# Keys, queries and values of three batches from split halves, and another order of work where attention hands over to the experts

## What was changed

- For batches 1 to 3, x and the weights of queries, keys and values are split into high and low fp32r halves (on GpSimd). A 'qk' or 'v' job is then six fp32r matmuls (three terms for each of two chunks) in place of two f32 ones. Batch 0 stays as it was.
- x arrives in halves of 512 tokens in a staging buffer that is shared with the stores of the plain output; the high part of x lies in the buffer that later takes the attention's output. Some constants share space with the residual's buffers. The 'v' jobs of batches 2 and 3 are some steps later.
- The fold of the router's weights multiplies both halves of the value weights: twice as many matmuls.
- At the handover the gates are computed ahead of the wait for the slot counts; the low parts of the first expert's weights are computed in the experts' block; its five row tiles are transposed into five PSUM places, with the high part on ScalarE and the low part on VectorE, as those of the other experts.

```diff
-            put(s0 + (36, 37, 41, 42, 43, 45, 49, 50)[i], ("v", b + 1, i))
+            put(s0 + ((41, 42, 43, 44, 45, 49, 50, 52) if b else (36, 37, 41, 42, 43, 45, 49, 50))[i], ("v", b + 1, i))
...
+        SPLIT_X = (14, 22)
...
+        def x_parts(b):
+            return aTs[b % 2][:].bitcast(F32R), x_lo
...
                 if grp % GROUPS == 0 and b < BATCH - 1:
-                    sp.wait_ge(s_full, number["qk", 2 * b + 1, 3] + 1)
-                    sp.dma_start(xT, xT_d[b + 1]).then_inc(s_xT, 16)
+                    if b == 0:
+                        sp.wait_ge(s_full, number["qk", KC - 1, 3] + 1)
+                        sp.wait_ge(s_wparts, 2)
+                    stored_plain(sp, b - 1)
+                    sp.dma_start(x_half, xT_d[b + 1][:, :, 0:HALF]).then_inc(s_xhalf, 16)
...
                 gather_heads(2 * grp)
+                if grp % GROUPS == 0 and b < BATCH - 1:
+                    sp.wait_ge(s_xparts, 2 * b + 1)
+                    sp.dma_start(x_half, xT_d[b + 1][:, :, HALF:]).then_inc(s_xhalf, 16)
...
+            def split_value_weights():
+                pool.wait_ge(s_wv, 16)
+                pool.wait_ge(s_centred, 1)
+                pool.tensor_copy(wvs[0][:], wv).then_inc(s_whigh, 1)
+                pool.wait_ge(s_whigh, 1)
+                pool.tensor_tensor(wvs[1][:], wv, wvs[0][:].bitcast(F32), ALU.subtract).then_inc(s_wparts, 1)
+            def split_key_weights():
...
+            def split_x(b, half):
+                n, cols = 2 * (b - 1) + half, slice(HALF * half, HALF * (half + 1))
+                high, low = (part[:, :, cols] for part in x_parts(b))
+                if b == 1:
+                    stored(pool, 0, 3)
+                else:
+                    pool.wait_ge(s_full, number["qk", 2 * b - 1, 2 * half + 1] + 1)
+                    pool.wait_ge(s_full, number["tile", b - 2, TB // 2 * (half + 1) - 1] + 1)
+                pool.wait_ge(s_xhalf, 16 * (n + 1))
+                pool.tensor_copy(high, x_half).then_inc(s_xhigh, 1)
+                pool.wait_ge(s_xhigh, n + 1)
+                pool.tensor_tensor(low, x_half, high.bitcast(F32), ALU.subtract).then_inc(s_xparts, 1)
...
+                if s == 3:
+                    split_value_weights()
+                if s == 7:
+                    split_key_weights()
+                if s % (STEPS * GROUPS) in SPLIT_X and s < STEPS * GROUPS * (BATCH - 1):
+                    split_x(s // (STEPS * GROUPS) + 1, SPLIT_X.index(s % (STEPS * GROUPS)))
...
                 if b:
-                    pe.wait_ge(s_xT, 16 * b)
+                    pe.wait_ge(s_wparts, 2)
+                    pe.wait_ge(s_xparts, 2 * (b - 1) + half + 1)
...
-                    for k in range(KC):
+                    for k in range(KC if c >= KC else 0):
+                        for n, (a, b) in enumerate(TERMS):
+                            ins = pe.matmul(misc[:], wqks[a][:, qk, k, P * ct:P * (ct + 1)],
+                                            x_parts(c // KC)[b][:, k, HALF * half:HALF * (half + 1)],
+                                            start=k == 0 and n == 0, stop=k == KC - 1 and n == 2)
+                    for k in range(KC if c < KC else 0):
                         ins = pe.matmul(misc[:], wqk[:, qk, k, P * ct:P * (ct + 1)],
...
+                    for k in range(KC if c else 0):
+                        for n, (a, b) in enumerate(TERMS):
+                            ins = pe.matmul(misc[:, 0:TOKEN], x_parts(c)[a][:, k, P * i:P * (i + 1)],
+                                            wvs[b][:, k, :], start=k == 0 and n == 0,
+                                            stop=k == KC - 1 and n == 2)
...
                 kind, c, i = (*job, 0)[:3]
                 misc = bank(job)
+                if kind == "place":
+                    gates(c)
                 dve.wait_ge(s_full, number[job] + 1)
...
             second_scale(BATCH - 1)
-            for n, (raw_w, parts_w) in enumerate(((raw1, w1s), (raw2, w2s))):
-                dve.wait_ge(s_whi, n + 1)
-                rows = raw_w.shape[1] // 2
-                for part in (slice(0, rows), slice(rows, 2 * rows)):
-                    dve.tensor_tensor(parts_w[:, 1, part], raw_w[:, part], parts_w[:, 0, part].bitcast(F32),
-                                      ALU.subtract)
...
+        def turned_bank(n):
+
+            return (tp[0][:], tp[1][:], yp[0][:], yp[1][:], hp[1][:, 0])[n] if n < ST else tp[n % 2][:]
...
-                if n >= 2:
+                if e and n >= 2:
                     pe.wait_ge(s_turned, n - 1)
...
             act.preload_act_table(ACT.Gelu)
+            for t in range(ST):
+                turned_high(0, t)
...
-                if e == 0:
-                    dve.tensor_copy(hi, src).then_inc(s_xhi, 1)
                 dve.wait_ge(s_xhi, n + 1)
...
+            first_remainders(raw1, w1s[0])
             for t in range(ST):
                 turned(0, t)
+            first_remainders(raw2, w2s[0])
```

More of the change, by code:

```diff
@@ L156, in attention @@
         raw1, raw2, w1s, w2s = weight_views(areas)
-        wqk = sb("wqk", [P, 2, KC, DIM])
-        wv = sb("wv", [P, KC, TOKEN])
+        wqks = [sb(f"wqk_{n}", [P, 2, KC, DIM], F32R) for n in ("hi", "lo")]
+        wvs = [sb(f"wv_{n}", [P, KC, TOKEN], F32R) for n in ("hi", "lo")]
         woT = sb("woT", [P, KC, TOKEN])
         woz = sb("woz", [P, TOKEN])
-        wop = sb("wop", [P, KC, DIM + P])
         wr = sb("wr", [P, KC, EXPERTS])
@@ L169, in attention @@
         slot_base = sb("slot_base", [P, TB, EXPERTS])
-        blank = sb("blank", [P, WIDE])
         token_no = sb("token_no", [P, BATCH * TB])
         ang = sb("ang", [P, 6, KC])
-        xT = sb("xT", [P, KC, SEQ])[:]
+        x_lo = sb("x_lo", [P, KC, SEQ], F32R)
         raws = [sb(f"raw{i}", [P, HALF]) for i in range(2)]
@@ L197, in attention @@
         ress = [sb(f"res{i}", [P, TB, WIDE]) for i in range(2)]
+        spare = ress[1][:].rearrange("p t d -> p (t d)")
+        wop = spare[:, 0:KC * (DIM + P)].rearrange("p (k n) -> p k n", k=KC)
+        blank = spare[:, KC * (DIM + P):KC * (DIM + P) + WIDE]
+        wv = spare[:, TB * WIDE - KC * TOKEN:].rearrange("p (k n) -> p k n", k=KC)
+        xT = ress[0][:].rearrange("p t d -> p (t d)")[:, 0:KC * SEQ].rearrange("p (k n) -> p k n", k=KC)
         stats = sb("stats", [P, TB, 6])
@@ L201, in attention @@
         again = sb("again", [P, BATCH, TB])
-        plain = [sb(f"plain{i}", [P, 2, DIM]) for i in range(2)]
+        staged = sb("staged", [P, KC * HALF])
+        plain = [staged[:, 2 * DIM * i:2 * DIM * (i + 1)].rearrange("p (t d) -> p t d", t=2) for i in range(2)]
+        wqk = staged[:].rearrange("p (q k n) -> p q k n", q=2, k=KC)
+        x_half = staged[:].rearrange("p (k n) -> p k n", k=KC)
         xlog = sb("xlog", [P, 2, TB, EXPERTS])
@@ L225, in attention @@
         s_raw, s_hi = sem("s_raw"), sem("s_hi")
-        s_const, s_wop, s_xT, s_res, s_zero = sem("s_const"), sem("s_wop"), sem("s_xT"), sem("s_res"), sem("s_zero")
+        s_const, s_wop, s_res, s_zero = sem("s_const"), sem("s_wop"), sem("s_res"), sem("s_zero")
+        s_xhalf = sem("s_x_half")
+        s_xlast, s_xhigh, s_xparts, s_whigh, s_wparts = (
+            sem("s_xT_last"), sem("s_x_high"), sem("s_x_parts"), sem("s_w_high"), sem("s_w_parts"))
         s_blank, s_w0, s_whi = sem("s_blank"), sem("s_w0"), sem("s_whi")
@@ L247, in attention @@
         s_base = [sem(f"s_base{i}") for i in range(2)]
-        last_plain = aTs[0].rearrange("p k n -> p (k n)").rearrange("p (t d) -> p t d", t=TB)
+        last_plain = qtrig.rearrange("p k n -> p (k n)").rearrange("p (t d) -> p t d", t=TB)
         g_full, g_free, g_row = sem("s_gen_full"), sem("s_gen_free"), sem("s_gen_row")
@@ L374, in _ @@
             sp.dma_start(br[:], br_d.to_broadcast((P, EXPERTS))).then_inc(s_const, 16)
-            sp.dma_start(blank[:], blank_d).then_inc(s_blank, 16)
+            sp.dma_start(blank, blank_d).then_inc(s_blank, 16)
             sp.dma_start(rev[:].rearrange("p t e -> p (t e)"), rev_d).then_inc(s_const, 16)
@@ L378, in _, with stored_plain @@
             sp.dma_start(slot_base[:].rearrange("p t e -> p (t e)"), base_d).then_inc(s_const, 16)
-            sp.dma_start(ress[0][:, :, 0:DIM], x_d[0]).then_inc(s_res, 16)
+            def stored_plain(eng, batches):
+                for i in range(2):
+                    if batches > 0:
+                        eng.wait_ge(s_base[i], 16 * TB // 4 * batches)
             def fill_direct(i):
@@ L440, in gather_heads @@
                 sp.wait_ge(s_norm, blk + 1)
-                if b >= 2 and blk % (2 * GROUPS) == 0:
-                    sp.wait_ge(s_full, number["tile", b - 2, TB - 1] + 1)
+                if b and blk % (2 * GROUPS) < 2:
+                    sp.wait_ge(s_full, number["qk", 2 * b + 1, 2 * qh + 1] + 1)
                 for j in range(GH):
@@ L460, in _ @@
                 if grp == 1:
-                    sp.dma_start(wop[:], wop_d).then_inc(s_wop, 16)
```

(78 more changed lines are left out.)

## What the kernel has to compute

```python
def attn(x, wq, wk, wv, wo, pope_bias):          # x: (4, 1024, 256), 16 heads of 16
    q = einsum('bsc,oc->bso', x, wq); k = einsum('bsc,oc->bso', x, wk); v = einsum('bsc,oc->bso', x, wv)
    q_mag, k_mag = softplus(q), softplus(k)      # per head, then times cos and sin of a position angle
    q_embed = stack([q_mag * cos(qp), q_mag * sin(qp)]); k_embed = stack([k_mag * cos(kp), k_mag * sin(kp)])
    attn = softmax(einsum('bhsd,bhtd->bhst', q_embed, k_embed) / 4)
    return einsum('bsc,oc->bso', einsum('bhst,bhtd->bhsd', attn, v), wo)

def ffn(x, router_w, router_b, w1, b1, w2, b2):  # 8 experts, top 2, capacity 640, hidden 1024
    gates = softmax(x @ router_w + router_b)
    buf = scatter of the tokens to (expert, slot)
    out = gelu(buf @ w1 + b1) @ w2 + b2
    return sum over experts of gathered(out) * gates

x = layernorm(x + attn(x)); x = layernorm(x + ffn(x))
```

## The kernel as it stood

| what | value |
|---|---|
| time, median of 3 runs | 961.52 us (957.97 to 962.7) |
| profiled execution | 961.35 us, span 959.6 us |
| TensorE matmul busy | 909.4 us, 95% |
| ScalarE busy | 729.2 us, 76% |
| VectorE busy | 622.3 us, 65% |
| GpSimd busy | 456.4 us, 48% |
| an exponential of 128x1024 (L689) | 1022 ns, 512 of them |
| 100 to 200 us: TensorE, ScalarE busy | 99.14 us, 83.53 us |
| 600 to 700 us: TensorE, ScalarE busy | 85.58 us, 68.06 us |
| TensorE waits for the handover (idle products of the experts' block) | 4.9 us |

### Profiler output for the unedited kernel

The page is one execution under the profiler, slowest core; times in us unless marked ns, Lnnn a source line. Parts: engine busy times, 40 slices in busy tenths (PEclk is TensorE's granted clock), DMA queues, the critical chain, the costliest instruction groups (busy, mean ns, idle before and its releaser), DMA issues. The chain is left out here.

```text
span 959.6 us, 19180 instructions
## 1 busy us (share of the span) xinstructions
PE 909.4 (95%) x7249; PEld 498.6 (52%) x7249; DVE 622.3 (65%) x1202; ACT 729.2 (76%) x889; POOL 456.4 (48%) x382
## 2 busy tenths in 40 slices
PE   8799999999989999998999999999579999999994
PEld 6333343344334334333333433334469999998993
DVE  5665446447785655777555577537737878888776
ACT  6588978887777899786789879987235887778873
POOL 0274225144364645526574454522614557566674
PEclk9999999999999999999999999999789999999998
DMA  7769442343534245353433524531263455534411
GB/s 220 237 224 343 149 156 76 118 143 133 192 133 161 105 135 188 111 187 118 156 109 108 186 95 168 169 107 36 80 210 113 123 180 177 164 116 142 140 59 56
DMA packets 62200, 139.73 MB, mean 146 GB/s; under 512 B 10242, under 2 KB 31299, under 8 KB 61584
## 3 DMA queue, kind: packets, MB, share of 16 engines
q1 hardware_dynamic: 41040, 74.46, 23.8%
q0 software_dynamic: 21056, 63.93, 18.8%
HBM read 71.43 MB, written 66.54 MB: 144 GB/s over the span
## 5 line engine op out<-in xcount | busy, mean ns | idle before, releaser
L689 ACT ACTIVATE prob<-spsum 128x1024 f32<-128x1024 f32 x512 | 493.1, 1022 | 112.3 <-PE spsum L881 103.3
L905 PE MATMUL opsum<-prob,val 128*17 128x512 f32 x2048 | 272.7, 602 | 1.3 <-DVE oraw L1271 0.4
L881 PE MATMUL spsum<-area_q 32*128 32x512 f32 x1536 | 133.1, 427 | 4.8 <-DMA area_q<-aT 3.1
L881 PE MATMUL spsum<-stacks 32*128 32x512 f32 x1536 | 134.7, 426 | 1.5 <-ACT prob L689 1.5
L881 PEld LDWEIGHTS spsum<-area_q 32*128 32x128 f32 x1536 | 72.9, 184 | 118.9 <-ACT prob L689 62.8
L881 PEld LDWEIGHTS spsum<-stacks 32*128 32x128 f32 x1536 | 73.9, 183 | 115.4 <-ACT prob L689 62.5
L1279 DVE RECIPROCAL oden<-oden 128x256 f32<-128x256 f32 x62 | 108.7, 1753 | 2.1
L574 POOL TENSOR_TENSOR onorm<-oraw,oden 128x512 f32<-128x512 f32 x31 | 41.7, 1345 | 120.8 <-DVE oden L1279 116.0
L517 POOL TENSOR_TENSOR square<-raw 128x512 bf16<-128x512 f32 x28 | 53.7, 1919 | 81.2 <-DVE raw L1077 81.1
L519 POOL TENSOR_TENSOR area_s<-emb,area_s 128x1024 fp32r<-128x1024 f32 x28 | 66.5, 2376 | 52.2 <-DVE area_s L1097 52.2
L533 POOL DMA_INDIRECT dispatched<-res,scatter_idx x64 | 66.2, 1034 | 50.3 <-issue 27.4
(11 more groups left out here) (217 smaller groups left out, 1286.4 us busy)
## 6 DMA issues: line engine op xcount, KB each, us to landing
split_scratch<-area_s POOLq DMA_DIRECT2D x60, 512.0 KB, 4.8
area_k<-in_w SPq DMA_DIRECT2D x16, 1024.0 KB, 7.4
stacks<-split_scratch SPq DMA_DIRECT2D x28, 512.0 KB, 5.0
area_q<-split_scratch SPq DMA_DIRECT2D x28, 512.0 KB
dispatched<-blank POOLq DMA_DIRECT2D x1, 5300.0 KB, 25.8
rows<-dispatched SPq DMA_DIRECT2D x7, 662.5 KB
res<-in_x SPq DMA_DIRECT2D x4, 1024.0 KB, 8.4
aT<-onorm SPq DMA_DIRECT2D x124, 32.0 KB
```

Source lines behind the costliest of these rows:

```text
L689: act.activation(prob[u % NPB][:], spsum[u % NSB][:].rearrange("p a n -> p (a n)"), ACT.Exp, scale=HD ** -0.5).then_inc(s_exp, 1)
L881: ins = pe.matmul(spsum[u % NSB][:, j % 2, :], kst[par][rows, a, P * kt:P * (kt + 1)], qst[par][rows, b, cols], start=i == 0, stop=i == 2 ...
L905: ins = pe.matmul(opsum[32 * j:32 * j + HD + 1, :], val[b % 2][:, kt, h0 + j, :], prob[(2 * s + j // 2) % NPB][:, HALF * (j % 2):HALF * (j ...
```

## On the chip

Change in run time: -1.5%.

The changed kernel takes 944.93 us (943.23 to 947.32) where the kernel before takes 959.75 us (957.02 to 962.7) beside it: a ratio of 0.9848, 95% interval 0.9815 to 0.9881, or 14.8 us less. The profiled execution has a span of 943.4 us against 959.6 us, 16.2 us less.

What follows compares the result with a forecast made beforehand. Attention steps without a job were taken as bound by ScalarE's two exponentials (2.04 us), those with one by TensorE. The terms 10 + 6 - 1.5 + 2.5 + 1.5 gave about 18.5 us less: 943 us, between 936 and 952.

Steps and rivals of the forecast that it cites:

- A shorter job shortens the kernel nearly one for one: In attention, steps with a job are set by TensorE while ScalarE waits, so time saved in a job leaves the kernel.
- A queries or keys job becomes 1.5 us, a values job 0.84 us: TensorE's jobs for batches 1 to 3, at 0.25 us per fp32r matmul: 0.4 and 0.24 us less each, 10 and 6 us.
- The doubled fold costs 1.5 us: The fold of the router's weights, with twice as many matmuls, was to add 1.5 us.
- What GpSimd gains in work fits in its idle half: GpSimd's splits of x and weights were to fit in its idle time, with no cost in the sum.
- 2.5 us at the handover, 1.5 us in the first expert: Savings from moved remainders and earlier gates (2.5 us), and from copies leaving VectorE and transposes not waiting for buffers (1.5 us).
- The strongest way to the other side: Late x of batch 1 delays GpSimd, TensorE waits each batch, fp32r jobs save only half: 966 us; chance of slower 0.02.

## Review

### Why the prediction was right, and where its sum was wrong

The forecast was 943 us, 18.5 us less, in a range of 936 to 952 us; the measured time is 944.93 us, 14.8 us less. The direction, the size and the range held. The sum behind them did not: it had the largest cause at nothing, and the cause that it had as the largest gave little. That the total was met is luck.

- **The main cause was not in the sum.** It is the moving of the values jobs of batches 2 and 3 (128 tokens projected to the values) from step 36 of a batch's 64 steps of attention on to step 41 on, which the prediction did not price. In the kernel before, in each of these two batches, the second of two neighbouring values jobs waited 2.46 us for VectorE, which had the slots of the scattered tokens and a reciprocal ahead of its copy, and TensorE then ran at a granted clock of 0.50, a value product in 1.91 us in place of 1.05. That one line moved, in the kernel before, took it from 964.73 to 955.2 us, 9.5 us of a total change of 14.8 to 16.1 us. Moved back in the changed kernel, the waits (5.3 us in two places) returned and the ratio to the kernel before rose from 0.984 to 0.990. The waits stood in the list of waits of the kernel before (for VectorE's copy of the values, 4.9 us in two waits), beside a diff that moved just these jobs.
- **"A shorter job shortens the kernel nearly one for one"** was right while nothing else moves: in steps 104 to 112, which hold five values jobs and one of queries or keys, the changed kernel with a single fold takes 21.50 us and the kernel with the moved jobs and the new handover but without halves 22.65 us, 1.15 less where the jobs say 1.07.
- **"A queries or keys job becomes 1.5 us, a values job 0.84 us": sizes off.** Measured are 1.59 and 0.93 us. The price came from long rows of like matmuls, their time divided by their number. The matmuls inside a job are even quicker than that (0.23 and 0.12 us), but the first and the last gap of each job are about 0.1 us longer, and a job is short enough for that to count. The halves save 24 x 0.32 + 24 x 0.15 = 11.3 us in the jobs, not 16 (which was 9.6 and 5.8, rounded up to 10 and 6). The Trainium skill, in "TensorE: Matmul & The Clock Gate", section "Wait — 56ns, not 53.3ns?", has 215.7 ns from start to start at 512 columns and full clock; by that page six would be an estimate of 1.3 us. The trace shows 0.23 us between starts, near to it, and 1.59 us for the job, and the measurement decides.
- **"The doubled fold costs 1.5 us": the direction right, half of the cost missing.** The fold (the product of the output weights with the router's part of the value weights, once in the kernel) takes 2.8 us in place of 1.4 at the full clock, and the clock fell to half right behind it or within it in both traces of the changed kernel. With a single fold the changed kernel took 944.83 us where the changed one took 947.72 us on the same chip, 2.9 us less.
- **"What GpSimd gains in work fits in its idle half": this step failed.** It fits in time, but not without cost to its neighbour. Beside GpSimd's subtraction for the low half of x, 2.45 us, a 0.18 us instruction of VectorE took 2.46 us, the copy of the outputs came late and TensorE waited 0.8 us for it. Steps 80 to 88 got 0.7 us longer with the halves, where their shorter job should have made them 0.3 us shorter; the same in steps 144 to 152. That is 2.0 us given back. And near step 20 TensorE waited 1.6 us for GpSimd's squares for the normalisation, which stand behind the first split of x in GpSimd's order.
- **Together the halves bring little as built.** With moved jobs and handover and no halves the kernel had a ratio of 0.985 (0.9827 to 0.9872); the whole change has 0.9848 and 0.9843, so the halves bring 0.2 to 0.7 us by these. With a single fold they were 6.4 us faster than without halves on one chip, and the double fold takes 2.9 us of that, which leaves 3.5 us. Both are within what the intervals allow, and so is nothing at all. Of the 11.3 us saved in the jobs, 6.4 arrive with the single fold. By the two traces 5.1 us are given back in attention: 2.0 in the two stretches above, 1.6 in the wait for the squares. The rest, 1.5 us, is in steps 2 and 3, where the clock fell to half near 40 us in the trace with halves and not in the one without. The trace of the kernel before shows that fall too (at 39.6 us), so whether the halves have a part in it stays open.
- **"2.5 us at the handover, 1.5 us in the first expert": size a little low, and the reason for the second part not borne out.** From the last value product to the first layer of the experts the trace goes from 42.6 to 38.7 us. Of these 3.9 us, 2.4 lie up to the end of the scatters, of which the two of 1.99 us, now 0.97 us, are 2.0; they no longer run beside VectorE's subtractions. Another 0.9 us lies between the load of the first rows and the first layer (6.6 us before, 5.7 after), where TensorE's transposes waited 1.6 us for VectorE before. The first expert is 1.45 us shorter, as forecast, but not because copies left VectorE: its first layer began at half clock for 3.2 us before and at full clock after. In one run with the new handover 2.3 us of it were at half clock, and the first expert took 30.41 us in place of 29.34. As a part by itself the new handover took the kernel with the moved jobs from 955.2 to 950.09 us, 5.1 us against the 4 forecast.
- **The strongest way to the other side** was that x of batch 1 lands late, that GpSimd behind it delays the splits and normalisations, and that TensorE waits in each batch, at 966 us. A small part of it came true, once and not in each batch: the 1.6 us wait for the squares of the normalisation. It came from GpSimd's order of work and not from a late x, as GpSimd did not wait for x there. No wait of TensorE for the halves of x is in the changed kernel's list of waits. A wait of 2.6 us for the scores' load at the third group of heads also stands there, but a kernel that is the one before word for word up to there had 3.8 us of it, so it is not this change's. The 966 us are not worked out either: fp32r matmuls at 0.27 us would make a job of 1.62 us and save 0.29 us of the forecast 0.4, not half.

So the total was met by errors that cancel: 9.5 us missing for the moved jobs and 1.1 us for the handover, and 11 to 14 us too much for the halves net of the fold (14.5 forecast, 0.2 to 3.5 measured).

### What to carry to other kernels

A diff that moves a job is a change of its own, however small beside the rest: look in the view of waits for what that job waits for now, and price the wait with the fall of the clock behind it. Splitting f32 into fp32r terms for short jobs was worth less than the rate of long rows of matmuls says, because of a fixed piece at each job's ends; measure the job from its start to the start of what follows. Work put on an idle GpSimd was not free for VectorE beside it, nor for the work behind it in GpSimd's own order: put it where neither has a chain that TensorE waits for.

### What the hardware showed that was not expected

- In the changed kernel with a single fold a VectorE instruction on one partition and 32 elements took 2.46 us in place of 0.18 us, just the length of GpSimd's subtraction (2.45 us) that had begun 0.02 us before it. The Trainium skill, in "SBUF — State Buffer", section "SBUF: two separate sides", says that the two engines share a pair of ports as an exclusive lock, held for the whole instruction, and that VectorE needs it also for an operation with two SBUF inputs when GpSimd's instruction reads SBUF. This trace agrees: both instructions are of that kind, and the small one was held to the end of the other (258.14 and 258.11 us).
- At the handover of the kernel before an indirect scatter of GpSimd took 1.99 us beside VectorE's subtractions of two SBUF tensors, and 0.98 us behind them. Whether it is the same lock the other way round is not shown.
- TensorE's clock fell to the 1.2 GHz level behind 24 recorded passes of 8 columns that followed each other without an idle gap (2.8 to 3.3 us), in all three traces with the long fold, and not behind 12 such passes (1.4 us), in the five traces with the short one. What TensorE did before the fall was dense in instructions and thin in columns.
- A wait of 2.5 to 2.7 us of TensorE had the 1.2 GHz level right behind it in all four places where it stood in a batch's values jobs (granted clock 0.50 for 3.4 us). The wait of 1.6 us had it in one of five traces.
